# Moving the next tile's norm to the tile's head, three weight blocks in every tile, earlier receptance weights, and an order of their own for the last two tiles

### Which function is being tuned?

```python
x = x + _layernorm(_L0_attn_ref(_layernorm(x), Wq, Wk, Wv, Wo, norm_w))
x = x + _layernorm(_L0_ffn_ref(_layernorm(x), W_r, W_k, W_v, mu_r, mu_k))

# _L0_attn_ref: gated linear attention, 8 heads of 128
q = silu(x @ Wq.T); f = sigmoid(x @ Wk.T); log_f = log_sigmoid(f); k = 1.0 - f; v = x @ Wv.T
S = exp(g_t)[..., :, None] * S + k_t[..., :, None] * v_t[..., None, :]   # per token
o_t = einsum('bhk,bhkv->bhv', q_t, S)
return _rmsnorm(out, norm_w) @ Wo.T

# _L0_ffn_ref
x_prev = concatenate([zeros((B, 1, C)), x[:, :-1, :]], axis=1)
xr = mu_r * x + (1.0 - mu_r) * x_prev
xk = mu_k * x + (1.0 - mu_k) * x_prev
r = sigmoid(xr @ W_r.T); k = xk @ W_k.T
return r * (square(relu(k)) @ W_v.T)
```

### What does the change do?

It edits the five engine programs and the schedule of the blocks; the arithmetic stays as it is.

- First half: tiles 2 to 15 stage three blocks each (blocks 0 to 41), all after the tile's pair; the norm of tile p+1 is applied behind the first key eviction of tile p, and the pair is written behind the second. The third block's high part is made ahead of `prep(p, 0)` on ScalarE. The x load stands behind the pair's store and the first block's load.
- The others, 42 to 63, are staged two per tile in tiles 1 to 11 of the "r" stage.
- The receptance weights are fetched ahead of `store_o(L)` and `load_o(3)`, in three parts; the first late block is loaded behind them.
- The last two tiles of "r" are written out by hand on each engine; the `wk2` weights are fetched from ScalarE's queue, and `load_ln(1)` follows `store_ln(L)` on SyncE's. The low parts of the first k2 operand move from GpSimd to VectorE.

```diff
     def stages_of(p):
-        if p == 2:
-            return [], [0, 1]
-        if p <= 10:
-            u = 2 + 3 * (p - 3)
-            return [u], [u + 1, u + 2]
-        return [], [26 + 2 * (p - 11), 27 + 2 * (p - 11)]
+        return range(3 * (p - 2), 3 * (p - 1))
     def late_stages(q):
-        return [34 + 2 * q, 35 + 2 * q] if 0 < q < L - 1 else []
+        return [40 + 2 * q, 41 + 2 * q] if 0 < q < 12 else []
...
 # ScalarE, first half
         for p in range(2, L):
-            head, behind = stages_of(p)
+            b0, b1, b2 = stages_of(p)
             put_k(p, 0)
-            for u in head:
-                stage_scale(u)
+            ln_apply(p + 1, 0)
+            ln_apply(p + 1, 1)
             put_k(p, 2)
+            ln_pair(p + 1)
             put_k(p, 4)
             put_k(p, 6)
             gate(p)
-            for u in head:
-                stage_high(u, None)
             gla_scores(p - 1, 0)
+            stage_scale(b0)
             put_q(p, 0)
+            stage_high(b0, p + 1)
             put_q(p, 2)
-            ln_apply(p + 1, 0)
-            ln_apply(p + 1, 1)
-            ln_pair(p + 1)
             gla_out(p - 1, 0)
             gla_scores(p - 1, 1)
+            stage_scale(b1)
             put_q(p, 4)
+            stage_high(b1, None)
             put_q(p, 6)
             gla_out(p - 1, 1)
-            stage_scale(behind[0])
+            stage_scale(b2)
             put_v(p, 0, 0)
-            stage_high(behind[0], p + 1)
+            stage_high(b2, None)
             prep(p, 0)
             put_v(p, 0, 1)
-            stage_scale(behind[1])
             put_v(p, 1, 0)
             prep(p, 1)
             put_v(p, 1, 1)
-            stage_high(behind[1], None)
...
 # VectorE, first half
             ln_stats(p + 1, 0)
             ln_stats(p + 1, 1)
+            ln_pair(p + 1)
             gla_scores(p - 1, 0)
-            for u in head:
-                stage_low(u)
             scan(p, 0)
-            ln_pair(p + 1)
+            stage_low(b0)
             gla_scores(p - 1, 1)
             scan(p, 1)
+            stage_low(b1)
             gla_rms(p - 1, 0)
             put_v(p, 0, 0)
             gla_rms(p - 1, 1)
-            stage_low(behind[0])
+            stage_low(b2)
...
 # GpSimd, first half
-            for u in head:
-                stage_sum(u)
             gate(p)
+            stage_sum(b0)
+            stage_sum(b1)
             gla_rms(p - 1, 0)
             gla_rms(p - 1, 1)
-            stage_sum(behind[0])
+            stage_sum(b2)
             prep(p, 0)
-            stage_sum(behind[1])
             prep(p, 1)
...
 # SyncE, first half
-            for u in head:
-                stage_store(u)
             if p == 2:
                 store_o(0)
+            turn_dma(p + 1)
+            stage_load(b0, p + 1)
             if p + 2 < nt:
                 load_x(p + 2)
-            turn_dma(p + 1)
-            stage_load(behind[0], p + 1)
-            stage_store(behind[0])
-            stage_load(behind[1], None)
+            stage_store(b0)
+            stage_load(b1, None)
+            stage_store(b1)
+            stage_load(b2, None)
             store_o(p - 1)
-            stage_store(behind[1])
-            if p < 10:
-                stage_load(behind[1] + 1, None)
+            stage_store(b2)
...
 # SyncE, between the halves
         load_o(2)
+        fetch_halved("wr", "high")
+        y.wait_ge(*done("o_mm", 0, 3))
+        fetch_halved("wr", "", (0, 1, 2, 5, 6))
         store_o(L)
         y.wait_ge(*done("o_lo", 2, "b"))
         load_o(3)
-        fetch_halved("wr", "high")
         store_x2(1)
         y.wait_ge(*done("lnd", 0, 1))
-        fetch_halved("wr", "")
-        stage_load(36, None)
+        fetch_halved("wr", "", (3, 4))
+        stage_load(42, None)
...
 # ScalarE, the last two tiles of "r"
+        first_product("r", L - 1, ("c21", "r", L - 2))
+        s.wait_ge(*done("o_mm", L, 4))
+        fetch_halved("wk2", "high")
+        receptance(L - 1, 1, 1)
+        r_high(L, "a")
+        receptance(L - 1, 0, 0)
+        k_previous(1)
+        receptance(L - 1, 0, 1)
+        r_high(L, "b")
+        receptance(L - 1, 1, 0)
+        first_product("r", L, ("c21", "r", L - 1))
+        fetch_halved("wk2", "")
+        k_high(1, "a")
+        k_high(1, "b")
...
 # SyncE, the last two tiles of "r"
+        store_ln(L)
+        load_ln(1)
+        store_r(L - 1, 0)
+        store_r(L - 1, 1)
+        load_ln(2)
```

More of the change, by code:

```diff
@@ L313, in stages_of @@
     def stages_of(p):
-        if p == 2:
-            return [], [0, 1]
-        if p <= 10:
-            u = 2 + 3 * (p - 3)
-            return [u], [u + 1, u + 2]
-        return [], [26 + 2 * (p - 11), 27 + 2 * (p - 11)]
-    def stage_before_pair(p):
-        head = stages_of(p - 1)[0]
-        return head[0] if head else stages_of(p - 2)[1][-1]
+        return range(3 * (p - 2), 3 * (p - 1))
     def late_stages(q):
-        return [34 + 2 * q, 35 + 2 * q] if 0 < q < L - 1 else []
-    def made_early(q):
-        return q >= L - 1
+        return [40 + 2 * q, 41 + 2 * q] if 0 < q < 12 else []
     ring = {"next": 0, "freed": {}, "bank": {}}
@@ L678, in tensor_program @@
             if q > 0:
-                products("r", q, xr_h, xr_l, SEVEN[:5])
+                products("r", q, xr_h, xr_l, SEVEN)
             if q == L - 2:
@@ L682, in tensor_program @@
                 turn_chunk(L, 1)
-            if q > 0:
-                products("r", q, xr_h, xr_l, SEVEN[5:])
         products_feat("k2", 1, xk_h, xk_l, SEVEN)
@@ L745, in ln_pair @@
                 if p > 3:
-                    s.wait_ge(*done("stage_l", stage_before_pair(p)))
-                    s.wait_ge(*done("stage_out", stage_before_pair(p)))
+                    s.wait_ge(*done("stage_l", stages_of(p - 2)[-1]))
+                    s.wait_ge(*done("stage_out", stages_of(p - 2)[-1]))
                 else:
@@ L1005, in shift_x2, with fetch_halved @@
                          bias=bb[:, k:k + 1]).then_inc(*mark("fin_b", q, j))
+        def fetch_halved(nm, part):
+            dst, scr = (S_h, wh_scr) if part == "high" else (S_l, wl_scr)
+            s.wait_ge(*done("stage_out", 47))
+            for k in range(7):
+                m = s.dma_start(out=dst[nm][:, k], in_=scr[nm][:, k * 2048:(k + 1) * 2048].rearrange(
+                    "p (c n) -> p c n", c=4))
+                if part == "high":
+                    m.then_inc(*mark(f"{PLACE[nm]}_in{k}", nm, part, by=16))
+                else:
+                    m.then_inc(*mark(f"{PLACE[nm]}_in{k}", nm, by=16))
         ln_apply(0, 1)
@@ L1123, in scalar_program @@
         normal(1, 1)
-        for q in range(nt):
+        for q in range(L - 1):
             for u in late_stages(q)[:1]:
@@ L1128, in scalar_program @@
             if q > 0:
-                if not made_early(q):
-                    r_high(q, "a")
+                r_high(q, "a")
                 r_high(q, "b")
[L1132 to L1135, removed]
+            if q > 1:
+                first_product("o", q + 2, ("c21", "r", q - 1))
             if q + 3 < nt:
                 o_high(q + 3, "a")
[L1138 to L1141, removed]
+            turn_chunk(q + 1, 0)
+            turn_chunk(q + 1, 1)
+            r_previous(q + 1)
             for u in late_stages(q)[1:]:
@@ L1147, in scalar_program @@
                 first_product("o", 3, ("c21", "o", 2))
[L1148 to L1155, removed]
+            else:
+                first_product("r", q, ("c21", "o", q + 2))
+            residual(q + 2, 0)
+            residual(q + 2, 1)
+            if q == L - 2:
+                r_high(L - 1, "a")
             if q > 0:
                 receptance(q, 1, 1)
-            if q + 2 < nt:
-                normal(q + 2, 0)
+            normal(q + 2, 0)
+            if q == L - 2:
+                normal(L, 1)
             if q > 0:
                 receptance(q, 0, 0)
[L1162 to L1166, removed]
+            if q < L - 2:
                 normal(q + 2, 1)
-            if q == L - 2:
+            else:
+                r_high(L - 1, "b")
                 turn_chunk(L, 0)
@@ L1172, in scalar_program @@
                 receptance(q, 0, 1)
+            if q == L - 2:
+                r_previous(L)
+            if q > 0:
                 receptance(q, 1, 0)
+        first_product("r", L - 1, ("c21", "r", L - 2))
[12 more added lines that the diff above has]
+        k_high(1, "b")
+        receptance(L, 1, 1)
+        receptance(L, 0, 0)
+        receptance(L, 0, 1)
+        k_previous(2)
+        receptance(L, 1, 0)
         first_product("k2", 1, ("c21", "r", L))
-        k_previous(2)
         k_high(2, "a")
@@ L1477, in vector_program @@
             put_v(p, 1, 1)
-            stage_low(behind[1])
         gla_scores(L - 1, 0)
@@ L1516, in vector_program @@
         fourth_sum("o", 2)
-        for q in range(nt):
-            if q < L - 1:
-                carry(q + 1)
+        for q in range(L - 1):
```

(91 more changed lines are left out.)

### What does the profiler show before the change?

How to read it: one execution, slowest core, us unless ns; L and a number is a source line. 1 busy time by engine, 2 the same in 40 slices (tenths; PEclk the granted TensorE clock), 3 DMA queues, 4 the chain that set the end, 5 groups by cost and what they waited for, 6 DMA issues and landing times.

```text
span 2635.0 us, 57122 instructions; the slowest of 8 cores (2605.6 to 2635.0 us)
## 1 busy us (share of the span) xinstructions
PE 2477.6 (94%) x21256; PEld 1712.6 (65%) x21256; DVE 1379.0 (52%) x2231; ACT 1346.7 (51%) x1763; POOL 1163.0 (44%) x964
## 2 busy tenths in 40 slices
PE   7999899988998999999987999999987999999997
PEld 7677777676776877777743444444445777677763
DVE  5534333343333443334455777767752576666765
ACT  6645545555454555545644565555543444554442
POOL 0413433234422334433456666666624555555441
PEclk9999999999999999999998999999998999999998
DMA  7032243322343322332547566567477333343222
GB/s 235 25 74 68 55 91 87 81 74 60 91 87 71 74 72 63 87 80 71 168 148 210 160 193 180 157 174 202 145 187 247 97 96 115 129 129 97 100 95 97
DMA packets 310272, 308.05 MB, mean 117 GB/s; under 512 B 183152, under 2 KB 248944, under 8 KB 307952
## 3 DMA queue, kind: packets, MB, share of 16 engines
q1 hardware_dynamic: 310000, 304.41, 41.2%
HBM read 161.23 MB, written 128.45 MB: 110 GB/s over the span
## 4 chain that ended last, share of the span: by engine, by line
PE 49%; DMA 11%; POOL 11%; ACT 9%; issue 7%; DVE 7%; SPq 5%; ACTq 0%; DVEq 0%; POOLq 0%
PE ps L525 24%; PE ps L541 10%; PE ps L373 7%; DMA ln_scr<-lnp 4%; PE ps L362 3%; POOL ebk L1664 2%; PE ps L386 2%; POOL kt_l L1666 2%; POOL ebk L1670 2%; DMA ln<-ln_scr 2%; DMA st_f<-woT 2%; SPq L1913 1%; POOL st_f L1695 1%; SPq L1893 1%; DMA st_f<-wrT 1%
## 5 line engine op out<-in xcount | busy, mean ns | idle before, releaser
L373 PE MATMUL ps<-lnh,wq 128*128 128x256 bf16 x1920 | 324.7, 277 | 26.9 <-ACT kf L762 26.9
L373 PE MATMUL ps<-lnh,wk 128*128 128x256 bf16 x1920 | 315.2, 273 | 0.0
L362 PE MATMUL ps<-wv,lnh 128*128 128x512 bf16 x1056 | 314.0, 379 | 0.0
L541 PE MATMUL ps<-xk_h,wk_h 128*128 128x128 f16 x1792 | 304.9, 220 | 8.8 <-POOL xk_l L1742 4.5
L541 PE MATMUL ps<-xk_h,wk_l 128*128 128x128 f16 x1792 | 304.9, 220 | 0.0
L541 PE MATMUL ps<-xk_l,wk_h 128*128 128x128 f16 x1792 | 304.8, 220 | 0.0
L373 PE MATMUL ps<-lnl,wq 128*128 128x256 bf16 x960 | 265.8, 277 | 0.0
L373 PE MATMUL ps<-lnl,wk 128*128 128x256 bf16 x960 | 261.7, 273 | 0.0
L1270 DVE TENSOR_TENSOR vt_l<-ps,vt_h 128x512 bf16<-128x512 f32 x66 | 44.8, 690 | 408.7 <-ACT vt_h L781 408.7
L1623 POOL TENSOR_TENSOR rrc<-rv,mhalf 128x1 f32<-128x1 f32 x33 | 18.2, 550 | 480.1 <-DVE rv L1315 480.1
L373 PEld LDWEIGHTS ps<-lnh,wq 128*128 128x128 bf16 x1920 | 188.7, 99 | 54.2 <-issue 30.4
(11 more groups left out here) (185 smaller groups left out, 6561.8 us busy)
## 6 DMA issues: line engine op xcount, KB each, us to landing
ou<-o_scr SPq DMA_DIRECT2D x33, 512.0 KB, 5.7
ln<-ln_scr SPq DMA_DIRECT2D x16, 1028.0 KB, 11.0
xt<-xN SPq DMA_DIRECT2D x16, 1024.0 KB, 6.9
o_scr<-os SPq DMA_DIRECT2D x16, 1024.0 KB, 5.5
x<-xN SPq DMA_DIRECT2D x16, 1024.0 KB, 7.6
x_scr<-x SPq DMA_DIRECT2D x16, 1024.0 KB, 5.7
r_scr<-rf SPq DMA_DIRECT2D x64, 256.0 KB, 4.5
x<-x_scr SPq DMA_DIRECT2D x16, 1024.0 KB, 8.2
```

The lines of the kernel that those rows point to most:

```text
L362: m = t.matmul(out[:], xo[:, ci, js], wo[:, ci, half(h)], start=ci == 0 and n == 0, stop=ci == NCH - 1 and n == 2)
L373: m = t.matmul(out[:, os], wo[:, ci, ds], xo[:, ci, ts], start=k == 0 and ci == 0 and n == 0, stop=k == 1 and ci == NCH - 1 and n == 2)
L541: m = t.matmul(out[:, fs], wo[:, SLOT[i], c, fs], xo[:, SLOT[i], cs], start=f == 0 and c == 0 and n == 0 and opens(q, i), stop=f == 3 and ...
```

### What were the times without the change?

| | |
|---|---|
| time, median of 3 runs | 2621.66 us (2618.69 to 2624.64) |
| the profiled execution's own time | 2636.76 us |
| its span on the slowest core | 2635.0 us (cores 2605.6 to 2635.0) |
| PE busy | 2477.6 us, 94% |
| PEld busy | 1712.6 us, 65% |
| DVE busy | 1379.0 us, 52% |
| ACT busy | 1346.7 us, 51% |
| POOL busy | 1163.0 us, 44% |
| granted TensorE clock, mean of the eight cores | 0.975 to 0.980 |

### Did it help?

New time over old: 1.0022, so close to no change.

| | before | after |
|---|---|---|
| time, median | 2623.64 us | 2628.90 us |
| ratio of the two | 1 | 1.0022 (95% interval 1.0014 to 1.0031) |
| span of the profiled execution, slowest core | 2635.0 us | 2623.8 us |
| PE busy / ACT busy / POOL busy | 2477.6 / 1346.7 / 1163.0 us | 2474.8 / 1348.9 / 1133.7 us |

What follows compares the result with a forecast made beforehand. The prediction took TensorE to bound most of the kernel, but a serial loop to bound tiles 3 to 10 of the first half and the second half's two handovers. 14 - 10 - 17 - 9 = -22 gave 2600 us, range 2560 to 2645.

Steps and rivals of the forecast that it cites:

- Which stretch is bound by the loop and not by TensorE: First half, tiles 3 to 10: one serial loop, not TensorE, sets the pace, 82.1 us a tile against an estimated 75.
- The loop of 80 us: First half, all 14 tiles: 34 us to the first block's high part, 11 for each of two more, 25 for preps.
- The first half at plus 14 us: First half: eight tiles at 82 and six at 75 make 1106; 14 at 80 make 1120, so 14 us more.
- Three us off the loop for the pair's store: First half: the pair leaves earlier, without the x load beside its 9.45 us store, taking 3 us off.
- Minus 10 at the handover: Start of the second half: receptance weights fetched earlier give back 10 us of TensorE's gap.
- minus 17 at the last two tiles: Last two receptance tiles: their own order, with the norm loaded ahead of the weights, returns 17 us.
- minus 9 for the clock: Stretches granted clock 0.90, such as 1400 to 1500 us: shorter gaps return some 9 us more.
- The prediction's way to slower: First half: three-block loop behind ScalarE's order takes 84 us on all tiles, plus 70 against 36 gained, 2655 us; slower 0.28.

### Why the prediction missed: the second half was sized right in sum, the first half's loop had another path

**The main cause of the outcome.** The change costs the first half 41 us and gives 35 us back behind it. With only the first half put back to its old form the kernel took 2589.53 us, ratio 0.9866 to before (0.9846 to 0.9887); with the whole change the ratio is 1.0022. Each tile of the first half is a loop from one store of the normalised pair to the next, with weight blocks staged in between. With three blocks a tile takes 82 us, with two about 75, which is TensorE's own pace; before, eight tiles had three blocks, and now all 14 that stage blocks have. In the changed loop ScalarE waits for the load of the tile's first weight block ahead of evicting the queries: it idles up to that load (9.19 us in the tile shown), TensorE waits 72.1 us over 13 tiles for the PSUM bank that the eviction frees, and everything behind TensorE comes later. With those two operations of the block moved behind the first two query evictions, and nothing else, the kernel took 2593.03 us, 0.9878 of before. Of the 41 us some 26 go with the third block in six tiles: with the blocks shared out as before, under the new order, the kernel took 2603.52 us. The other 15 (interval some 10 either way) lie between that kernel and the one with the old order too, so the new order was a loss by itself.

**Which stretch is bound by the loop and not by TensorE: right.** The prediction said that the aliased pair and blocks, with ScalarE's order around them, set the pace of the tiles with three blocks, and that adding a third block would bring the others to it. With the third block taken out of the six tiles again, those that were read fell from 82.0 to 77.1 and 74.9 us and the kernel lost 26 us.

**The loop of 80 us: the step that failed.** The prediction summed 34 us to the first block, 11 for each of two more and 25 for the two preps, and took the three blocks as the path. Run with the query evictions ahead, the chain is just that: from the end of one tile's last value eviction (540.8 us) it is 31.4 us to the end of the first block's high part, 10.3 and 12.3 to those of the next two, and 26.0 to the next tile's last value eviction, 80.0 in all. (The 28 us that it read for the two preps before ran to the start of the last row; to its end they are 30.1.) But the changed kernel's path is longer: from the first block's load to the query eviction (569.69 us), through 11.93 us of query products, the attention output and the first value product on TensorE, to the rms root on GpSimd at 592.52 and the preps at 596.36, 82.6 us in this tile and 82.0 over 12. The prediction looked at which data each step needs and not at what stood behind the waiting instruction in ScalarE's program. The trace shows it: TensorE had finished query products by 558 us, ScalarE evicted none of them until it had dealt with the load (from 567.47 us), and TensorE waited 6.52 us, until 570.44, with its clock down to 0.50 behind the wait. The Trainium skill, page "PSUM — Partial Sum Buffer", section "Engine vs sequencer instructions", says that ScalarE's queue is strictly first in, first out; by that rule a wait for a weight block also holds an eviction whose own data are ready, and the trace agrees.

**The first half at plus 14 us: 27 us too low.** Over the 12 tiles between the first and the last of the pair's stores that were read, the forecast stands for 960 us (12 at 80) against 949 before (seven at 82, five at 75). The medians of the eight cores are 981 and 942 us. So some 21 us of the miss are the loop, longer than 80 us, and some 7 are the kernel before, whose loop was read from its slowest core (955 us there).

**Three us off the loop for the pair's store: too little.** Without the x load just ahead of it the store fell from 9.45 to 4.4 us, 5 us. It is in the loop, but the tile with three blocks stayed at 82 us, as the path through TensorE was longer by as much.

**Minus 10 at the handover, minus 17 at the last two tiles, minus 9 for the clock: right in sum.** Together 36 us were forecast and 35 measured, with the old first half under the changed rest. The last two tiles' order is worth about 16 us (ratio 1.0084 when it alone was put back, against 1.0022; interval some 7 us either way): in 1900 to 2100 us TensorE is busy for 182.48 us at 0.96 of its clock with it and 170.33 at 0.92 without, 12 us more of work in a stretch that got 17.8 us shorter. For the handover's 10 there are some 7: with the old first half the stretch from the first output to the first receptance product is 4.5 us shorter than before, and the receptance stretch 20.3, of which the last two tiles have 17.8. TensorE's longest wait for the first receptance sums fell from 14.4 to 7.2 us. A clock of 0.92 is the mean of stretches at its two levels, 2.4 and 1.2 GHz: it was 1.00 in 1500 to 1900 us before, where TensorE was busy for 397.7 of 400 us, and 0.50 right behind a wait of 6.52 us. What the clock gave was not measured apart from the waits, and the stretch from the first k2 to the last v2 product got some 6 us shorter, a gain that the prediction had not named. So that the sum came out so close is in part luck.

**The other side.** The prediction's way to slower was the loop at 84 us on all tiles and 2655 us. It had the right place and the right sign: 82 us gave 2629.

### What carries over to other kernels?

In a program of in-order engines, a wait costs whatever stands behind it: before a load's consumer is placed, read which evictions follow it, and put ahead of it those that free a bank for the matrix engine. When a chain is summed for a new order, sum also the path that goes over the fullest engine; two loops here were 80.0 and 82.0 us long, and the shorter one was the one predicted. A change with several parts that moves the time by 0.2% can hold 41 us lost and 35 won: undo one part at a time, and keep the one that pays.

### What did the runs show of the hardware?

The store of the 1 MB pair took 4.3 to 5.0 us in the changed kernel, as the median of a core's 13 stores, with no x load issued just ahead of it, and 8.5 to 9.2 us in the kernel before, with a 1 MB x load issued just ahead of it on the same queue. SyncE's two transposing issues took 2.79 and 2.84 us in the tile shown (1.4 to 4.5 over the first half), and the next load, whose own issue took 0.62 us, stood behind them. After a wait of 6.52 us TensorE's granted clock was 0.50, where it had been 1.00, and 96 products took 11.93 us in place of 10.51.
